# Moving transfers in the last stage of a two-layer attention kernel: order, size and issuing engine

## The chip, the cores and the metric

The kernel runs on one core of a Trainium2 chip. The metric is the device time of one execution in microseconds (us); less is better. The core has a matrix engine (TensorE, PE in the profile), VectorE (DVE), ScalarE (ACT), GpSimd (POOL), and SyncE (SP), which here only issues transfers. All transfers run on the core's 16 DMA engines.

## The reference

Two layers run one after the other on 8 batch elements. The first is a transformer layer (layer norm, causal self-attention, cross-attention, MLP) on 8 x 256 x 512. The second, which the change is in, is a style attention: per element and for 16 heads of 16 channels and 512 positions it takes the softmax-weighted mean and standard deviation of the values and applies them to the normalised input.

```
q = Wq x + bq;  k = Wk kv + bk;  v = Wv kv + bv        # x, kv: 256 channels x 512 positions
attn = softmax over keys (q*scale . k, masked keys -inf) # per head, 512 x 512
mean = attn v;  ex2 = attn (v*v)
std  = sqrt(relu(ex2 - mean*mean))
out  = (instance_norm(x, mask) * std + mean) * mask
```

`x` of this stage is what the first layer left in DRAM (`x3`, "x" in the profile's names); `kv` is the context, `in_context`.

## The kernel before

All of it is written out by hand: each engine has its own program, engines meet at semaphores, and the order of the instructions on an engine is the order in the source. The first layer takes the span up to about 1225 us; from there on the style stage runs, `style_phase`.

The style stage works through the 8 elements in steps b = -1 to 7 (`step(b, ...)` on each engine). Step -1 only prepares element 0. In step b the attention of element b is finished, the queries, keys, values and row maxima of element b + 1 are made, the inputs of element b + 2 are loaded, and the results of element b - 1 are normalised and stored ("late" work). Steps 2 to 5 are a loop on SP, ScalarE, VectorE and GpSimd; on TensorE steps 1 to 6 are a loop. Each step has 16 s-steps (s = 0 to 15), and each s-step has two halves.

In a half s-step TensorE runs one rescoring (`rescore_pair`, L2129: keys times queries into `ps_s`), one scoring of the next element (`score_pair`, L2105, only for row maxima, which VectorE takes), and a part of the weighted sums (`weigh`, L2149, into `ps_m` and `ps_d`). ScalarE takes the exponential of `ps_s` (`exp_pair`, L1758), and the next rescoring waits for it, since `ps_s` has one buffer. At s = 0, 1, 8, 9 come projections of q and k (L2073), at s = 11 and 13 of v (L2086).

Scoring runs ahead by 10 s-steps: from s = 6 on, TensorE scores the first half of the next element's heads. It waits there for `stacked[0]` and `mask_placed`. Rescoring needs the row maxima: it waits for them at s = 0 (half 0 of the heads) and at s = 8 (half 1):

```
if s % 8 == 0 and i == 0:
    pe.wait_ge(max_placed[s // 8], 2 * DMA * (b + 1))
```

Partitions are changed over DRAM, and all of this is issued by SP, in the order of its `step`:

- `write_rows` writes q's or k's rows (768 KB: two copies of the rounded part, one of the rest) to `qk_rows`; `place_rows` reads them back into `q_stack` and `k_stack`, two reads of 384 KB each for q and for k, into 48 partitions each.
- `place_mask` puts the key mask's row into `k_stack`, 2 x 16 KB.
- `place_max` writes the maxima's 16 rows (32 KB, `max_rows`), waits for the landing, and reads them into `q_stack` (2 x 16 KB).
- `place_recips` writes the reciprocals of the softmax sums (`newton`, 128 partitions x 512, of which each 8th row is used) to `recip_rows`, waits for the landing, and reads them into `recip_b` with four reads that repeat each row 16 times (128 KB each).
- `move_moments` moves a group's sums from `raw` to `raw_mean` and `raw_second` (2 x 128 KB).
- `load_xc` loads the inputs of element b + 2 (512 KB of x and 512 KB of the context), `load_keep` its mask; `load_final` loads x again for the end, and `store` writes the result.

The source of a `recip_b` read is a view of four rows, each repeated (L1543 and L1544):

```
src = recip_rows.rearrange("(h x) t -> h x t", h=4)[:, 8 * g:8 * g + 1, :]
sp.dma_start(recip_b[row:row + 64, g // 2, :], src.to_broadcast([4, D, T])
```

VectorE's `keep_recips` ends the reciprocals at s = 4 and `split_max` the maxima at s = 6 and 14. At s = 8 to 11 the late work runs: VectorE's `scale` (waits for `recip_b`), ScalarE's `square_mean`, VectorE's `variance`, `normalise` and `clip`, and ScalarE's `root`, with two loads of activation tables around it.

Of the kernel before, what the change touches and what calls it, by code (L numbers as in the profile page):

```python
# [40 lines left out]
def counted_to(engine, value):  # L41

    return value if isinstance(value, int) else engine.to_reg(value)
# [1241 lines left out]
def style_phase(nc, x_in, context, keep, out, wq, wk, wv, b_stack, minus_lo, bv):  # L1285
# [26 lines left out]
    def has_max(s, kind):  # L1312
        return s in MAXES and (kind == "mid" or (MAXES[s] == 1) == (kind == "last"))
# [24 lines left out]
    with ExitStack() as ctx:  # L1338
# [13 lines left out]
        max_rows = nc.dram_tensor(f"{name}_max_rows", [2, 2 * HT, T], F32).ap()  # L1352
        recip_rows = nc.dram_tensor(f"{name}_recip_rows", [P, T], F32).ap()

# [88 lines left out]
        with nc.Block() as block:  # L1443

            @block.sync
            def _(sp):
                def load_xc(b, kind):
                    if not (isinstance(b, int) and b < 1):
                        n_split = counted_to(sp, 2 * (b - 1) + kind + 1)
                        sp.wait_ge(ident_made, 1)  # L1450
                        sp.wait_ge(xc_lo_made, n_split)
                    sp.dma_start(xc[:, kind, :, :], (x_v, c_v)[kind][b]).then_inc(xc_loaded[kind], DMA)

                def load_keep(b):
                    sp.dma_start(keep_u8[:, :], keep[b]).then_inc(keep_loaded, DMA)
# [74 lines left out]
                def place_recips(b):  # L1530

                    n_placed = counted_to(sp, GROUPS * DMA * b)
                    n_written = counted_to(sp, DMA * (b + 1))
                    n_made = counted_to(sp, b + 1)
                    sp.wait_ge(ident_made, 1)
                    sp.wait_ge(recips_made, n_made)
                    if not (isinstance(b, int) and b < 1):
                        sp.wait_ge(recips_placed, n_placed)
                    sp.dma_start(recip_rows, newton[:, :]).then_inc(recips_written, DMA)
                    sp.wait_ge(recips_written, n_written)  # L1540
                    for g in range(GROUPS):
                        row = 64 * (g % 2)
                        src = recip_rows.rearrange("(h x) t -> h x t", h=4)[:, 8 * g:8 * g + 1, :]  # L1543
                        sp.dma_start(recip_b[row:row + 64, g // 2, :], src.to_broadcast([4, D, T])  # L1544
                                     ).then_inc(recips_placed, DMA)
# [33 lines left out]
                def step(b, par, first=False, second=False, tail=0):  # L1579
                    pre = isinstance(b, int) and b < 0  # L1580
                    late = not (pre or first)
                    if late:
                        move_moments(b - 1, 2)
                    if tail < 2:
                        write_rows(b, 0, 0)
                    if late:
                        move_moments(b - 1, 3)
                    if tail < 2:
                        write_rows(b, 0, 1)
                        for kind in range(2):  # L1590
                            place_rows(b, par, 0, kind)
                        place_mask(b, par)
                    if late:
                        place_recips(b - 1)
                    if tail < 1:
                        load_xc(b + 2, 0)
                        load_xc(b + 2, 1)
                        load_keep(b + 2)
                    if not pre:
# [8 lines left out]
                    if tail < 2:  # L1608
                        for kind in range(2):
                            place_rows(b, par, 1, kind)  # L1610
                        place_max(b, par, 0)
                    if late:
# [11 lines left out]
                step(B - 1, 1, tail=2)  # L1624
                move_moments(B - 1, 2)
                move_moments(B - 1, 3)
# [111 lines left out]
            def _(act):  # L1738
# [9 lines left out]
                def copy_max(b, s):  # L1748
                    act.wait_ge(turn_filled, turn(b, (s, "max")) + 1)
                    nc.scalar.activation(max_hi[:, :], ps_a[0:2 * HT, half_of(b, (s, "max")), 0, :], ACT.Copy  # L1750
                                         ).then_inc(max_hi_made, 1)

                def exp_pair(b, s, i, first=False):
                    hg, m = s // 2, s % 2
# [50 lines left out]

                def step(b, par, kind="mid", first=False, second=False):
                    late = kind != "pre" and not first
                    for s in range(STEPS):
                        if kind != "pre":
                            exp_pair(b, s, 0, first)  # L1810
                        if has_max(s, kind):
                            copy_max(b, s)
# [9 lines left out]
                        if late:  # L1822
# [5 lines left out]
                            if s in (4, 6, 7, 8):  # L1828
                                sums(b - 1, (4, 6, 7, 8).index(s), second)
                            if s == 9:  # L1830
                                square_mean(b - 1, second)
# [6 lines left out]
                with act.Fori(1, (B - 2) // 2) as i:  # L1838
                    step(2 * i, 0)
                    step(2 * i + 1, 1)  # L1840
                step(B - 2, 0)
                step(B - 1, 1, "last")
                copy_raw(B - 1, GROUPS - 1)
# [9 lines left out]
            def _(dve):  # L1853
# [145 lines left out]
                def step(b, par, kind="mid", first=False, second=False, tail=0):  # L1999
                    late = kind != "pre" and not first  # L2000
                    for s in range(STEPS):
# [8 lines left out]
                        if s == 8 and late:  # L2010
                            scale(b - 1, 0, second)
                        if s == 10 and late:
                            clip(b - 1)
# [19 lines left out]
                        if s == 8 and late:  # L2033
                            scale(b - 1, 1)
                        if s == 9 and late:
                            variance(b - 1)
                        if s == 10 and late:
                            normalise(b - 1)

# [264 lines left out]
```

## Time and profile before

| | |
|---|---|
| time, median of 3 runs | 1972.96 us (1970.65 to 1975.96) |
| time of the profiled execution | 1974.92 us |
| its span, first to last instruction | 1973.1 us |
| busy: PE, DVE, ACT, POOL | 1635.2 us (83%), 1163.4 (59%), 970.1 (49%), 328.6 (17%) |
| chain that ended last: PE, DMA, ACT, issue | 16%, 9%, 4%, 3% of the span |
| of the chain: `style_max_rows<-style_max_row` | 3% |
| of the chain: `style_recip_rows<-style_newton` | 2% |
| transfers of queue q1 (issued by SP) | 137444 packets, 187.08 MB |

The span is what the rows are measured in, from the first instruction; the execution's own time has 1.8 us around it. Busy shares are means over both layers. The chain is the work that ended last, followed back from the end; a line of it is time that something else waited for. A timeline's bracket gives the idle time of the engine in front of an instruction, and what ended it.

### The profile page before, as it was taken

The page shows a single profiled execution, that of the slowest core. Times are in us where ns is not written, and L with a number is a line of the kernel's source. Part 1 is how long each engine was busy: PE and PEld are TensorE (multiplying, and loading weights), DVE is VectorE, ACT ScalarE, POOL GpSimd, SP SyncE. Part 2 cuts the span into 40 slices and gives each one's busy share as a digit, 9 for nine tenths or more (in the row PEclk, how much of TensorE's full clock was granted, in tenths as well). Part 3 has the DMA queues.
Part 4 walks back from the last instruction along what each step waited for, and adds up shares of the span by engine and source line. Part 5 has one row for each costly group of instructions (what it writes and reads, how often), then busy time and mean ns, then how long its engine had stood idle before and what let it go on. Part 6 is the DMA issues. An engine that isn't in the chain of part 4 may idle for free. (4 is left out here: it accounts for less than half of the span.)

```text
span 1973.1 us, 32750 instructions
## 1 busy us (share of the span) xinstructions
PE 1635.2 (83%) x11072; PEld 1118.6 (57%) x11072; DVE 1163.4 (59%) x2295; ACT 970.1 (49%) x2059; POOL 328.6 (17%) x338
## 2 busy tenths in 40 slices
PE   5888899878888888689999997289797877879882
PEld 4777777667777777578888886133232222323320
DVE  5777777778777777642222221376576665767641
ACT  3666666656666666521111111035565554656573
POOL 3011111111111111122121221001021120302111
PEclk9999999999999999789999999569898988989996
DMA  6334444644444445320000001554465445555311
GB/s 197 70 96 101 99 105 107 165 104 126 117 114 115 115 116 152 106 80 33 33 33 32 32 22 59 129 115 106 109 163 124 124 104 126 136 129 134 95 51 60
DMA packets 140668, 199.13 MB, mean 101 GB/s; under 512 B 20508, under 2 KB 72356, under 8 KB 140548
## 3 DMA queue, kind: packets, MB, share of 16 engines
q1 hardware_dynamic: 137444, 187.08, 37.0%
q0 software_dynamic: 3104, 10.49, 1.8%
q8 instruction: 70, 1.15, 0.3%
q14 instruction: 50, 0.41, 0.1%
HBM read 93.75 MB, written 44.56 MB: 70 GB/s over the span
## 5 line engine op out<-in xcount | busy, mean ns | idle before, releaser
L1894 DVE TENSOR_REDUCE style_mx<-style_ps_a 128x2 f32<-128x1024 f32 x256 | 309.7, 1222 | 108.6 <-PE style_ps_a L2105 107.7
L1758 ACT ACTIVATE style_probs<-style_ps_s 128x1024 f32<-128x1024 f32 x256 | 261.8, 1023 | 195.4 <-PE style_ps_s L2129 194.4
L455 ACT ACTIVATE attn_sc<-attn_sc,attn_neg_max 128x256 f32<-128x256 f32 x512 | 254.2, 501 | 78.2 <-DVE attn_neg_max L613 77.0
L613 DVE CUSTOM_DVE_ANT_0 attn_sc<-attn_sc,attn_mask_add 128x256 f32<-128x256 f32 x512 | 210.9, 467 | 18.4 <-DVE attn_sc L602 0.2
L2129 PEld LDWEIGHTS style_ps_s<-style_q_stack,style_k_stack 51*128 51x128 f32 x512 | 50.3, 192 | 292.7 <-ACT style_probs L1758 191.2
L1166 DVE TENSOR_TENSOR mlp_g_lo<-mlp_g,mlp_g_hi 128x512 fp32r<-128x512 f32 x64 | 50.5, 788 | 277.0 <-POOL mlp_g_hi L1063 277.0
L465 ACT ACTIVATE attn_probs_t<-attn_ps_t 128x1024 f32<-128x1024 f32 x128 | 130.9, 1022 | 160.5 <-PE attn_ps_t L822 160.3
L2129 PE MATMUL style_ps_s<-style_q_stack,style_k_stack 51*128 51x512 f32 x512 | 135.2, 524 | 83.7 <-DMA style_q_stack<-style_max_rows 49.5
L602 DVE TENSOR_TENSOR attn_sc<-attn_ps_s,attn_mask_mul 128x1024 f32<-128x1024 f32 x128 | 155.5, 1215 | 82.6 <-PE attn_ps_s L810 60.0
L1119 ACT ACTIVATE mlp_g<-mlp_ps_h,mlp_b_col 128x256 f32<-128x256 f32 x128 | 53.8, 472 | 297.4 <-PE mlp_ps_h L1223 297.4
L822 PE MATMUL attn_ps_t<-attn_ident,attn_sc 128*128 128x128 f32 x1024 | 137.2, 278 | 18.1 <-ACT attn_probs_t L465 18.1
L2149 PE MATMUL style_ps_m<-style_probs,style_vv 128*32 128x512 f32 x1024 | 147.7, 651 | 0.0
L1223 PE MATMUL mlp_ps_h<-mlp_y_hi,mlp_w_hi 128*128 128x256 f32 x512 | 146.8, 287 | 0.0
L1223 PE MATMUL mlp_ps_h<-mlp_y_hi,mlp_w_lo 128*128 128x256 f32 x512 | 145.4, 284 | 0.0
L1223 PE MATMUL mlp_ps_h<-mlp_y_lo,mlp_w_hi 128*128 128x256 f32 x512 | 145.1, 283 | 0.0
L2105 PE MATMUL style_ps_a<-style_k_stack,style_q_stack 49*128 49x512 f32 x512 | 114.0, 441 | 37.2 <-DMA style_k_stack<-style_key_row 24.7
L2149 PE MATMUL style_ps_d<-style_probs,style_place 128*32 128x512 f32 x1024 | 141.7, 626 | 0.0
L739 PE MATMUL attn_ps_p<-attn_y_hi,attn_w_hi 128*128 128x256 f32 x384 | 116.1, 302 | 28.5 <-ACT attn_x_ln L434 13.8
L822 PEld LDWEIGHTS attn_ps_t<-attn_ident,attn_sc 128*128 128x128 f32 x1024 | 118.2, 144 | 20.1 <-issue 20.1
L739 PE MATMUL attn_ps_p<-attn_y_hi,attn_w_lo 128*128 128x256 f32 x384 | 111.9, 291 | 0.0
L739 PE MATMUL attn_ps_p<-attn_y_lo,attn_w_hi 128*128 128x256 f32 x384 | 111.6, 291 | 0.0
L810 PE MATMUL attn_ps_s<-attn_k_stack,attn_q_stack 96*128 96x256 f32 x512 | 88.9, 297 | 20.6 <-DVE attn_sc L602 20.3
(175 smaller groups left out, 3480.7 us busy)
## 6 DMA issues: line engine op xcount, KB each, us to landing
attn_q_stack<-attn_qk_hi SPq DMA_DIRECT2D x256, 64.0 KB, 2.1
style_qk_rows<-style_qk_hi SPq DMA_DIRECT2D x32, 512.0 KB, 2.9
attn_k_stack<-attn_qk_hi SPq DMA_DIRECT2D x240, 64.0 KB, 2.0
style_q_stack<-style_qk_rows SPq DMA_DIRECT2D x32, 384.0 KB, 6.9
style_k_stack<-style_qk_rows SPq DMA_DIRECT2D x32, 384.0 KB, 9.5
attn_q_stack<-attn_qk_lo SPq DMA_DIRECT2D x128, 64.0 KB, 2.0
x<-attn_x_res SPq DMA_DIRECT2D x16, 512.0 KB, 3.0
style_qk_rows<-style_qk_lo SPq DMA_DIRECT2D x32, 256.0 KB, 3.6
```

Of the source, the lines that this page charges most:

```text
L455: nc.scalar.activation(sc[:, u % NS, h, t, :], sc[:, u % NS, h, t, :], ACT.Exp, bias=neg_max[:, u % NS, h, t:t + 1], scale=-1.0, accum_out ...
L465: nc.scalar.activation(probs_t[:, grp % 2, 2 * (u % 2):2 * (u % 2) + 2, :, :], ps_t[:, :, :, :], ACT.Copy).then_inc(probs_made, 1)
L602: nc.vector.tensor_tensor(sc[:, s, :, :, :].rearrange("p h t k -> p h (t k)"), ps_s[:, :, :, :].rearrange("p h t k -> p h (t k)"), mask_mu ...
L613: nc.vector.tensor_tensor_reduce(out=sc[:, s, h, t, :], in0=sc[:, s, h, t, :], in1=mask_add[:, t, :], scale=-1.0, scalar=3e38, op0=ALU.add ...
L739: ins = nc.tensor.matmul(out, l_slice(lhs[a], k), r_slice(rhs[w], k), start=(n == 0), stop=(n == 3 * steps - 1))
L822: ins = nc.tensor.transpose(ps_t[:, h, k, t * P:t * P + P], sc[:, u % NS, h, t, k * P:k * P + P], ident[:, :])
L1223: ins = nc.tensor.matmul(ps_h[:, m % 2, i, :], w[c][:, k, col:col + P], a[par][:, k, :], start=(n == 0), stop=(n == 3 * KT - 1))
L1758: nc.scalar.activation(probs[:, hg % 2, 2 * m:2 * m + 2, i, :], ps_s[:, :, :], ACT.Exp, scale=SCALE).then_inc(exped, 1)
L1894: nc.vector.tensor_reduce(mx[:, 2 * (m % 2) + i, m // 2 % 4::4], ps_a[:, half_of(b, key), :, :], axis=AX.X, op=ALU.max).then_inc(turn_read, 1)
L2105: ins = nc.tensor.matmul(ps_a[:, half_of(b, key), e, :], q_stack[64 * e:64 * e + K_SCORE, p, j, t * P:t * P + P], k_stack[64 * e:64 * e + ...
L2129: ins = nc.tensor.matmul(ps_s[:, e, :], k_stack[64 * e:64 * e + K_MAX, par, j, col:col + P], q_stack[64 * e:64 * e + K_MAX, par, j, :], st ...
L2149: ins = nc.tensor.matmul((ps_m, ps_d)[is_sum][2 * D * h:2 * D * h + 2 * D, :], lhs, probs[:, hg % 2, h, i, :], start=(half == 0 and i == 0 ...
```

## The change

It reorders SP's program in the style stage, writes 16 rows of reciprocals in place of 128, and gives `load_xc` to ScalarE:

- `place_mask` and `load_keep` come first in SP's step. 
- `recip_rows` has 16 rows; `newton[::8, :]` is written, and the `recip_b` reads take their rows from it. Their sizes and shapes stay.
- `move_moments(b, 2)` moves from the head of the next step to the end of step b, in front of `place_max(b, par, 0)`.
- ScalarE issues the loads of x and of the context between the two exponentials of s = 2 and s = 4, with a wait for the split of the element before (`xc_lo_made`). SP no longer issues them.
- `square_mean` on ScalarE goes from s = 9 to s = 10. On VectorE `normalise` goes from s = 10 to s = 9, `variance` from 9 to 10, and `clip` from 10 to 11.

```diff
--- before.py
+++ after.py
@@ -1350,7 +1350,7 @@
 
         qk_rows = nc.dram_tensor(f"{name}_qk_rows", [2, 2, P, 3, T], F32).ap()
         max_rows = nc.dram_tensor(f"{name}_max_rows", [2, 2 * HT, T], F32).ap()
-        recip_rows = nc.dram_tensor(f"{name}_recip_rows", [P, T], F32).ap()
+        recip_rows = nc.dram_tensor(f"{name}_recip_rows", [NH, T], F32).ap()
 
         w_hi = sb("w_hi", [P, 2, CT, C], F32R)
         w_lo = sb("w_lo", [P, 2, CT, C], F32R)
@@ -1445,10 +1445,6 @@
             @block.sync
             def _(sp):
                 def load_xc(b, kind):
-                    if not (isinstance(b, int) and b < 1):
-                        n_split = counted_to(sp, 2 * (b - 1) + kind + 1)
-                        sp.wait_ge(ident_made, 1)
-                        sp.wait_ge(xc_lo_made, n_split)
                     sp.dma_start(xc[:, kind, :, :], (x_v, c_v)[kind][b]).then_inc(xc_loaded[kind], DMA)
 
                 def load_keep(b):
@@ -1536,11 +1532,11 @@
                     sp.wait_ge(recips_made, n_made)
                     if not (isinstance(b, int) and b < 1):
                         sp.wait_ge(recips_placed, n_placed)
-                    sp.dma_start(recip_rows, newton[:, :]).then_inc(recips_written, DMA)
+                    sp.dma_start(recip_rows, newton[::8, :]).then_inc(recips_written, DMA)
                     sp.wait_ge(recips_written, n_written)
                     for g in range(GROUPS):
                         row = 64 * (g % 2)
-                        src = recip_rows.rearrange("(h x) t -> h x t", h=4)[:, 8 * g:8 * g + 1, :]
+                        src = recip_rows.rearrange("(h x) t -> h x t", h=4)[:, g:g + 1, :]
                         sp.dma_start(recip_b[row:row + 64, g // 2, :], src.to_broadcast([4, D, T])
                                      ).then_inc(recips_placed, DMA)
 
@@ -1579,9 +1575,10 @@
                 def step(b, par, first=False, second=False, tail=0):
                     pre = isinstance(b, int) and b < 0
                     late = not (pre or first)
-                    if late:
-                        move_moments(b - 1, 2)
                     if tail < 2:
+                        place_mask(b, par)
+                        if tail < 1:
+                            load_keep(b + 2)
                         write_rows(b, 0, 0)
                     if late:
                         move_moments(b - 1, 3)
@@ -1589,13 +1586,8 @@
                         write_rows(b, 0, 1)
                         for kind in range(2):
                             place_rows(b, par, 0, kind)
-                        place_mask(b, par)
                     if late:
                         place_recips(b - 1)
-                    if tail < 1:
-                        load_xc(b + 2, 0)
-                        load_xc(b + 2, 1)
-                        load_keep(b + 2)
                     if not pre:
                         place_max(b, par, 1)
                     if not pre:
@@ -1608,6 +1600,9 @@
                     if tail < 2:
                         for kind in range(2):
                             place_rows(b, par, 1, kind)
+                    if not pre:
+                        move_moments(b, 2)
+                    if tail < 2:
                         place_max(b, par, 0)
                     if late:
                         store(b - 1)
@@ -1622,7 +1617,6 @@
                     step(2 * i + 1, 1)
                 step(B - 2, 0, tail=1)
                 step(B - 1, 1, tail=2)
-                move_moments(B - 1, 2)
                 move_moments(B - 1, 3)
                 place_recips(B - 1)
                 store(B - 1)
@@ -1750,6 +1744,10 @@
                     nc.scalar.activation(max_hi[:, :], ps_a[0:2 * HT, half_of(b, (s, "max")), 0, :], ACT.Copy
                                          ).then_inc(max_hi_made, 1)
 
+                def load_xc(b, kind):
+                    act.wait_ge(xc_lo_made, 2 * (b - 1) + kind + 1)
+                    nc.scalar.dma_start(xc[:, kind, :, :], (x_v, c_v)[kind][b]).then_inc(xc_loaded[kind], DMA)
+
                 def exp_pair(b, s, i, first=False):
                     hg, m = s // 2, s % 2
                     act.wait_ge(rescored, PAIRS * b + 2 * s + i + 1)
@@ -1803,11 +1801,13 @@
                 nc.scalar.preload_act_table_set(EXP_AND_LN)
                 act.wait_ge(consts_loaded, NCONST * DMA)
 
-                def step(b, par, kind="mid", first=False, second=False):
+                def step(b, par, kind="mid", first=False, second=False, tail=0):
                     late = kind != "pre" and not first
                     for s in range(STEPS):
                         if kind != "pre":
                             exp_pair(b, s, 0, first)
+                        if s in (2, 4) and tail < 1:
+                            load_xc(b + 2, s // 2 - 1)
                         if has_max(s, kind):
                             copy_max(b, s)
                         if s == 1 and late:
@@ -1827,7 +1827,7 @@
                                 rough_recip(b - 1)
                             if s in (4, 6, 7, 8):
                                 sums(b - 1, (4, 6, 7, 8).index(s), second)
-                            if s == 9:
+                            if s == 10:
                                 square_mean(b - 1, second)
                             if s == 11:
                                 root(b - 1)
@@ -1838,8 +1838,8 @@
                 with act.Fori(1, (B - 2) // 2) as i:
                     step(2 * i, 0)
                     step(2 * i + 1, 1)
-                step(B - 2, 0)
-                step(B - 1, 1, "last")
+                step(B - 2, 0, tail=1)
+                step(B - 1, 1, "last", tail=2)
                 copy_raw(B - 1, GROUPS - 1)
                 copy_den(B - 1)
                 take_log(B - 1)
@@ -2009,7 +2009,7 @@
                             keep_recips(b - 1)
                         if s == 8 and late:
                             scale(b - 1, 0, second)
-                        if s == 10 and late:
+                        if s == 11 and late:
                             clip(b - 1)
                         if s == 12 and tail < 1:
                             split_xc(b + 2, 0)
@@ -2033,9 +2033,9 @@
                         if s == 8 and late:
                             scale(b - 1, 1)
                         if s == 9 and late:
+                            normalise(b - 1)
+                        if s == 10 and late:
                             variance(b - 1)
-                        if s == 10 and late:
-                            normalise(b - 1)
 
                 step(-1, 1, "pre")
                 step(0, 0, first=True)
```

## Rows read from the trace of the kernel before

**Rows 1.** The page's fifth part: one costly group, its busy and idle time.
```profile
L2129 PE MATMUL style_ps_s<-style_q_stack,style_k_stack 51*128 51x512 f32 x512 | 135.2, 524 | 83.7 <-DMA style_q_stack<-style_max_rows 49.5
```

**Rows 2.** Timeline of TensorE: start us, us, instruction, idle time before it and releaser.
```profile
1420.20 0.80 PE L2129 MATMUL style_ps_s<-style_q_stack,style_k_stack 51*128 51x512 f32 x2 [7.75 <-DMA style_q_stack<-style_max_rows]
...
1571.23 0.49 PE L2105 MATMUL style_ps_a<-style_k_stack,style_q_stack 49*128 49x512 f32 x2 [1.24 <-DMA style_k_stack<-style_key_row]
...
1586.34 0.80 PE L2129 MATMUL style_ps_s<-style_q_stack,style_k_stack 51*128 51x512 f32 x2 [8.08 <-DMA style_q_stack<-style_max_rows]
...
1592.35 0.50 PE L2073 MATMUL style_ps_a<-style_xc_hi,style_w_hi 128*128 128x512 f32 x1
...
1755.14 0.80 PE L2129 MATMUL style_ps_s<-style_q_stack,style_k_stack 51*128 51x512 f32 x2 [8.91 <-DMA style_q_stack<-style_max_rows]
...
1833.00 0.80 PE L2129 MATMUL style_ps_s<-style_q_stack,style_k_stack 51*128 51x512 f32 x2 [3.87 <-DMA style_q_stack<-style_max_rows]
...
1838.57 0.50 PE L2073 MATMUL style_ps_a<-style_xc_hi,style_w_hi 128*128 128x512 f32 x1
```

**Rows 3.** Timeline of SP's DMA queue: start us, us of issuing, line, what.
```profile
1404.08 2.29 SPq L1544 DMA_DIRECT2D style_recip_b<-style_recip_rows  x4
...
1556.80 0.37 SPq L1466 DMA_DIRECT2D style_qk_rows<-style_qk_hi  x1
...
1560.75 0.79 SPq L1482 DMA_DIRECT2D style_k_stack<-style_qk_rows  x2
...
1571.42 2.28 SPq L1544 DMA_DIRECT2D style_recip_b<-style_recip_rows  x4
...
1573.95 0.41 SPq L1452 DMA_DIRECT2D style_xc<-x  x1
...
1739.31 2.29 SPq L1544 DMA_DIRECT2D style_recip_b<-style_recip_rows  x4
...
1820.82 2.27 SPq L1544 DMA_DIRECT2D style_recip_b<-style_recip_rows  x4
```

**Rows 4.** The chain of work that ended last: start us, us, what.
```profile
1302.97 1.55 DMA style_max_rows<-style_max_row
...
1565.53 5.87 DMA style_recip_rows<-style_newton
...
1575.61 8.24 DMA style_max_rows<-style_max_row
...
1823.49 7.10 DMA style_max_rows<-style_max_row
...
1948.33 2.03 DMA style_recip_rows<-style_newton
...
1952.17 6.30 DMA style_recip_b<-style_recip_rows
```

**Rows 5.** Busy time in stretches; the last two columns are DMA share and GB/s.
```profile
1558.00:1560.00 2.00, 2.00 (x18) 0.61 (x20) 1.81 (x2) 1.97 (x3) 0.00 (x0) 1.00 1.03 334
...
1562.00:1570.00 8.00, 8.00 (x58) 2.01 (x50) 7.14 (x8) 5.88 (x8) 0.00 (x0) 1.00 1.07 158
...
1577.00:1581.00 4.00, 1.25 (x12) 0.16 (x8) 1.23 (x1) 1.63 (x3) 0.00 (x0) 1.00 0.94 259
...
1952.00:1957.00 5.00, 0.00 (x0) 0.00 (x0) 0.00 (x0) 0.00 (x0) 0.00 (x0) 0.50 0.24 91
```

**Rows 6.** Timeline of ScalarE in step 3, the exponentials of s=2.
```profile
1556.33 1.02 ACT L1758 ACTIVATE style_probs<-style_ps_s 128x1024 f32<-128x1024 f32 x1
...
1557.95 1.02 ACT L1758 ACTIVATE style_probs<-style_ps_s 128x1024 f32<-128x1024 f32 x1 [0.60 <-PE style_ps_s L2129]
```

**Rows 7.** Timeline of TensorE in steps -1 and 0, and at step 3's s=10.
```profile
1268.39 1.22 PE L2105 MATMUL style_ps_a<-style_k_stack,style_q_stack 49*128 49x512 f32 x4 [16.63 <-DMA style_k_stack<-style_key_row]
...
1334.64 0.49 PE L2105 MATMUL style_ps_a<-style_k_stack,style_q_stack 49*128 49x512 f32 x2 [2.42 <-DMA style_k_stack<-style_qk_rows]
...
1602.36 0.50 PE L2129 MATMUL style_ps_s<-style_q_stack,style_k_stack 51*128 51x512 f32 x2 [0.97 <-ACT style_probs L1758]
```

## The prediction

> **What bounds the kernel now.** The page's fifth part comes first: of TensorE's idle time in front of the rescoring matmuls (L2129) most ends with a transfer, the maxima's rows going into `q_stack` [rows 1]. TensorE's timeline gives the place. In step 3 it stops 8.08 us in front of the rescoring of s=8 and restarts at 1586.34; steps 1 and 5 show 7.75 and 8.91 [rows 2]. A smaller stop of 1.24 us is at s=6, where the scores need the next element's stacked rows and mask [rows 2]. So once in a step a DMA, not an engine, sets the time.
>
> SP's timeline and the chain then say what that DMA is late for [rows 3, 4]. In step 3 SP issues k's rows (1556.80), stacks them (1560.75), issues the mask's two rows and writes the reciprocals; this write takes 5.87 us and lands at 1571.40. SP then issues four `recip_b` reads from 1571.42 and the two input loads from 1573.95. The maxima's write, issued at 1575.61, takes 8.24 us. The same shape of write takes 1.55 us with nothing ahead of it [rows 4], so about 6.7 us of it is queue.
>
> Step 6 is the kernel's own experiment: it loads no inputs. Its maxima's write still takes 7.10 us, and TensorE still stops 3.87 us [rows 2, 4]. What is left in front there is `recip_b`. Alone, at the kernel's end, those four reads land 6.30 us after the last is issued [rows 4], and the 16 DMA engines are then 0.24 busy, that is four of them, at 91 GB/s [rows 5]. The change doesn't touch these reads. The loads are thus only part of the stop.
>
> **The change, part by part.** I measure from the landing of the reciprocals (where `recip_b` is first issued) to TensorE's restart. In steps 1 to 5 it is 16.12, 15.44, 14.92, 15.86 and 15.83 us, mean 15.63; in step 6, without loads, 12.18 (1833.00 less 1820.82) [rows 2, 3], where the first, the third and the last of the five stand.
>
> (a) Loads out of this stretch: 12.18 - 15.63 = -3.45 us in each of steps 1 to 5.
>
> (b) Restart: the first matmuls after the stop take 0.80 us where the same take 0.50 later, and from restart to the next projection it is 6.01 us in step 3 and 5.57 after step 6's shorter stop [rows 2]: -0.4. Below it is 0, if the stop stays as long.
>
> (c) 16 rows of reciprocals in place of 128: 32 KB for 256 KB. In quiet the two sizes take 1.55 and 2.03 us [rows 4]; behind other rows the 224 KB saved are worth up to 0.7 us, at the 334 GB/s of the other row writes [rows 5]. I take -0.6. The mask's two issues go to the step's head, where SP otherwise waits for q's rows; the 32 KB that they free behind the stacked rows are 0.2 us at 158 GB/s [rows 5], 0.8 if a quarter of the engines carries them, or 0 where others fill the place; taken as -0.3. Together -0.9 where reciprocals are on the path, -0.3 in steps -1 and 0, where only the mask is.
>
> (d) The same loads, now from ScalarE at s=2 and s=4. s=2's first exponential starts at 1556.33 [rows 6], so the load of x comes out with the write of k's rows (1556.80) and that of the context two s-steps later, in the middle of the stacking; in step -1, where ScalarE has no exponentials, both come out at once, with the row writes. Here everything is behind them: the stacked rows, then the reciprocals, `recip_b`, the maxima. Call L what the two loads together add to the landing of the stacked rows. The engines are fully busy there: 1.03 at 334 GB/s while rows are written, 1.07 at 158 GB/s during stacking [rows 5]. In the stretch where the loads run now (1577 to 1581) the engines take 0.94 x 4.00 = 3.76 us for about 1.04 MB, the size of both loads; so 3.8 us is L if nothing overlaps. But stacking moves 158 GB/s where loads move 259: its engines are mostly waiting for something else, and a second stream may fit in. So L is 0 from below. I take x in full (1.9, since the row writes leave no rate to spare) and half for the context (0.9): L = 2.8.
>
> What it costs to issue them: each is one more instruction between two exponentials, about the 0.4 us that SP takes for it [rows 3], against 0.60 of idle time between them [rows 6]; and until s=8 ScalarE waits for the DMA anyway: 0. The new waits of ScalarE are for splits made in the step before, and the exponentials are queued behind them: 0. SP's mask now waits at the head for the last rescoring of the step before, with q's rows behind it; that is done by then: 0. The third group's moments move ahead of the other half of the maxima; their copy is ScalarE's at s=13, the maxima's at s=14, so the queue is free again: 0, at most the 1.1 us that its two issues take.
>
> (e) The square of the mean moves from behind s=9's projection to s=10, the variance and clip with it. Now it costs TensorE 0.97 us at s=10 [rows 7]. After, it delays s=11's exponential, and the clip comes later for the root. I count -0.3, between -0.9 and 0.
>
> **Sum.** Steps 1 to 5: L - 3.45 - 0.4 - 0.9 - 0.3 = L - 5.05 each. Steps -1 and 0 also load, but their loads now stand behind the stacked rows and in nobody's way, while TensorE does wait for these rows (16.63 and 2.42 us idle [rows 7]): L - 0.3 each, a loss. Step 6: -0.9 - 0.3 = -1.2. Step 7 stacks nothing: -0.45 for its smaller write, -0.3. The last write: -0.5. Total 7L - 28.3; with L = 2.8 it is 19.6 - 28.3 = -8.7 us. The profiled execution took 1974.92 us (span 1973.1), so 1966.2 by its own time; the median of the runs is 1972.96, 2.0 lower, and by it I predict 1964.3. With 7L - 28.3 the change breaks even at L = 4.0.
>
> What is late next: at s=6 TensorE waits L - 0.3 longer, some 3.7 us for 1.24, and at s=8 still about 4, for `recip_b`.
>
> **Rivals.** *The loads hide.* L between 0 and 1.5: the second stream runs in the waits of the stacking. For it: 158 GB/s at full busy share. Against it: the row writes at 334. At L = 0 it is 1972.96 - 28.3 = 1944.7.
>
> *The loads are paid in full.* L about 3.8: the DMA work ahead of the maxima is the same as before, only in another order, and the gain is the small write and mask against two losses in steps -1 and 0: 7 x 3.8 - 28.3 = -1.7, 1971.3. For it: busy shares of 1.03 and 1.07. The Trainium skill says this outright (DMA: Bandwidth & Descriptors, "Issuing engines are not separate DMA queues"): transfers started by several engines run on the same 16 DMA engines and interleave, and a second issuer saves only issue time. By that rule alone the sum would be this 1971.3; the trace of before has one issuer in this stage and can't show it.
>
> *The loads go at the stacking's pace* (the slower side): if each descriptor, of whichever stream, waits as long as those of the stacking do, 1.04 MB at 158 GB/s is L = 6.6 in the stacked rows' landing: 7 x 6.6 - 28.3 = +17.9, 1990.9. It decides from L = 4.0 on. Against it: part of the loads runs ahead of the stacking, with the faster writes.
>
> **How the numbers follow.** Forecast (L 2.0 to 3.2, or 1958.7 to 1967.1) 0.42, loads hidden 0.25, paid in full 0.20, stacking's pace 0.13. About 0.3% (5.9 us) is what a measurement of this kernel can tell from no change: faster by more needs L under 3.2, slower L over 4.9. So faster 0.42 + 0.25, less 0.01 for mishaps, is 0.66; same 0.21; slower 0.13. The 8-in-10 range cuts off the last of the hidden case (below 1947) and the upper part of the pace case (above 1979).
>
> **What would show it.** The first matmul of s=6 in steps 1 to 5 should come about 3.7 us after TensorE went idle; the reciprocals should land about 1.9 us later after k's stacking than now; from their landing to the restart should be near 12.2 us; the stop at s=8 about 4 us. The maxima's write should still take over 5 us, behind `recip_b`. In steps -1 and 0 the scores should start some 2.5 us later. If s=6 shows no longer stop, L is near 0 and the time nearer 1945; if the stop at s=8 has gone altogether, my reading of `recip_b` is wrong. If s=6 waits over 5 us, the change is slower.

## The result, and the profile after

The change is faster: 1951.55 us (median of 4 runs, 1944.54 to 1954.22) against 1974.46 us before (4 runs beside them, 1970.65 to 1980.46). The ratio is 0.9876, 95% interval 0.9839 to 0.9912, so 17 to 32 us less by the interval, 22.9 by the medians. The forecast was 8.7 us less, 1964.3 us, in a range of 1947 to 1979. The direction was right, the forecast size a bit over a third of what came. The profiled execution took 1954.22 us, with a span of 1952.4. Its style stage begins 1.85 us earlier than in the profile of before (first projection at 1245.05 against 1246.90), and nothing in the first layer was changed; so in these two profiles the stage gained 18.8 us, and its steps are compared with each other.

The page's fifth part of the kernel after: the wait for the maxima in front of the rescoring has shrunk (49.5 us in [rows 1]), and the scoring now waits longer for the stacked rows.

```profile
L2129 PE MATMUL style_ps_s<-style_q_stack,style_k_stack 51*128 51x512 f32 x512 | 135.0, 524 | 56.7 <-DMA style_q_stack<-style_max_rows 27.2
...
L2105 PE MATMUL style_ps_a<-style_k_stack,style_q_stack 49*128 49x512 f32 x512 | 114.6, 444 | 44.3 <-DMA style_k_stack<-style_qk_rows 36.1
```

TensorE's timeline in step 3 and at the restart of step 6 (start us, us, instruction, idle time and its releaser):

```profile
1565.77 0.50 PE L2105 MATMUL style_ps_a<-style_k_stack,style_q_stack 49*128 49x512 f32 x2 [1.57 <-DMA style_k_stack<-style_qk_rows]
...
1578.14 0.80 PE L2129 MATMUL style_ps_s<-style_q_stack,style_k_stack 51*128 51x512 f32 x2 [3.82 <-DMA style_q_stack<-style_max_rows]
...
1583.89 0.50 PE L2073 MATMUL style_ps_a<-style_xc_hi,style_w_hi 128*128 128x512 f32 x1
...
1814.52 0.50 PE L2129 MATMUL style_ps_s<-style_q_stack,style_k_stack 51*128 51x512 f32 x2 [3.75 <-DMA style_q_stack<-style_max_rows]
```

Against [rows 2], step 3's stop at s=8 is 3.82 us in place of 8.08, and its stop at s=6 is 1.57 in place of 1.24. Over steps 1 to 5 the stop at s=8 is 3.94 us on average (4.58, 2.14, 3.82, 4.10, 5.04), and the one at s=6 is 2.17. From the restart to the next projection it is 5.75 us in step 3 (6.01 before); over steps 1 to 5 the means are 5.52 and 5.63. The mean stop at s=6 was 1.50 us before.

The queues of SP and ScalarE in the same step (start us, us of issuing, line, what):

```profile
1551.01 0.37 SPq L1462 DMA_DIRECT2D style_qk_rows<-style_qk_hi  x1
...
1557.09 0.79 SPq L1478 DMA_DIRECT2D style_k_stack<-style_qk_rows  x2
...
1566.82 2.31 SPq L1540 DMA_DIRECT2D style_recip_b<-style_recip_rows  x4
...
1569.32 0.41 SPq L1506 DMA_DIRECT2D style_max_rows<-style_max_row  x1
```

```profile
1550.13 0.38 ACTq L1749 DMA_DIRECT2D style_xc<-x  x1
1550.54 1.02 ACT L1756 ACTIVATE style_probs<-style_ps_s 128x1024 f32<-128x1024 f32 x1
...
1557.76 0.38 ACTq L1749 DMA_DIRECT2D style_xc<-in_context  x1
```

ScalarE issues x at 1550.13, in front of k's row write (1551.01), and the context at 1557.76, just behind k's stacking (1557.09). I use two stretches from here on. From k's row write to the landing of the reciprocals (the first `recip_b` issue) it is 15.81 us here and 14.62 in step 3 of before [rows 3]; over steps 1 to 5 the means are 16.17 and 14.95. From that landing to TensorE's restart it is 11.32 us here; the means are 11.40 and 15.63. So in each of these steps the change lost 1.2 us ahead of the landing and won 4.2 behind it.

The chain of the kernel after, and busy time in stretches of step 3 at the same distance from k's row write as in [rows 5], with one behind the landing:

```profile
1558.97 0.69 DVE style_newton L1939
...
1559.72 7.09 DMA style_recip_rows<-style_newton
...
1569.32 6.42 DMA style_max_rows<-style_max_row
...
1930.36 7.41 DMA style_recip_b<-style_recip_rows
```

```profile
1552.20:1554.20 2.00, 2.00 (x18) 0.61 (x20) 1.80 (x2) 1.97 (x3) 0.00 (x0) 1.00 1.03 364
...
1556.20:1564.20 8.00, 8.00 (x58) 2.01 (x50) 7.13 (x8) 5.89 (x8) 0.00 (x0) 1.00 1.06 179
...
1571.50:1574.50 3.00, 2.82 (x22) 0.61 (x20) 2.35 (x2) 2.36 (x3) 0.00 (x0) 1.00 0.26 99
```

The first two lines say what the reciprocals' write starts after: VectorE's last step of the reciprocals (`newton`), not SP's transfers ahead of it. In steps 1 to 5 of both kernels the write is issued 8.7 us behind k's row write, although SP issues k's stacking 5.8 us behind it in the mean now and 4.3 before. So the 1.2 us that were lost ahead of the landing lie in this write: from its issue to the landing it is 7.45 us in the mean, 6.23 before.

The maxima's write still takes 6.42 us (8.24 in [rows 4]), though no load is in front of it: the engines are a quarter busy (0.26 at 99 GB/s), as `recip_b` leaves them; alone, at the end, its reads land after 7.41 us (6.30 before). And with the loads in the stretch, the row writes and the stacking together move 364 and 179 GB/s, where before it was 334 and 158 [rows 5].

In steps -1 and 0 the stacked rows come later, as [rows 7] are to be compared with; the last line is the second rescoring of step 3's s=12, the next one that waits 0.5 us or more behind s=9:

```profile
1269.41 1.22 PE L2105 MATMUL style_ps_a<-style_k_stack,style_q_stack 49*128 49x512 f32 x4 [19.52 <-DMA style_k_stack<-style_qk_rows]
...
1335.33 0.79 PE L2105 MATMUL style_ps_a<-style_k_stack,style_q_stack 49*128 49x512 f32 x2 [4.09 <-DMA style_k_stack<-style_qk_rows]
...
1602.77 0.50 PE L2129 MATMUL style_ps_s<-style_q_stack,style_k_stack 51*128 51x512 f32 x2 [1.16 <-ACT style_probs L1756]
```

### The profile page after: what moved, and what is told of

Same layout as the page of the kernel before. It is cut to its first block and busy times, and to the rows that moved or that the text cites. A ratio compares the mean times of both kernels' runs of the same rounds, so it can differ in the third digit from the quotient of the medians.

```text
span 1952.4 us, 32742 instructions
## 1 busy us (share of the span) xinstructions
PE 1634.9 (84%) x11072; PEld 1117.9 (57%) x11072; DVE 1162.4 (60%) x2295; ACT 969.4 (50%) x2059; POOL 328.5 (17%) x338
## 5 line engine op out<-in xcount | busy, mean ns | idle before, releaser
L739 PE MATMUL attn_ps_p<-attn_y_hi,attn_w_hi 128*128 128x256 f32 x384 | 116.1, 302 | 27.8 <-ACT attn_x_ln L434 13.8
```

What stands on the lines that cost most here:

```text
L739: ins = nc.tensor.matmul(out, l_slice(lhs[a], k), r_slice(rhs[w], k), start=(n == 0), stop=(n == 3 * steps - 1))
```

## The experiments

All ratios are to the kernel before, run beside them on the same chip; each kernel was timed in five rounds.

**The loads alone.** The kernel before, with ScalarE issuing the loads.

```diff
+                        if s in (2, 4) and tail < 1:      # ScalarE, behind exp_pair(b, s, 0)
+                            load_xc(b + 2, s // 2 - 1)
...
-                        load_xc(b + 2, 0)                 # SP, behind place_recips(b - 1)
-                        load_xc(b + 2, 1)
```

> The kernel before, with one part of the change alone: the two input loads issued by ScalarE at s=2 and s=4. Theory A (the loads leave the stretch between the reciprocals and the restart, and are paid for in part in front of the stacked rows, L about 2 us): the landing of the reciprocals to the restart falls from 15.6 to about 12 us, the stretch from k's row write to the landing grows from 14.95 to about 17 us, steps -1 and 0 lose 2 us each; 5 x (2.1 - 3.7 - 0.4) + 2 x 2.1 = -5.8 us, ratio 0.997. Theory B (the gain of the change comes from the small parts, the loads only change places): ratio 1.000 or above. Theory C (the loads hide in the stacking, L near 0): 5 x -4.1 = -20 us, ratio 0.990.

Measured 0.9956 (0.9941 to 0.9971), 9.0 us less by the medians. Theory A in kind: from landing to restart it is 11.67 us on average (15.63 before), from the row write to the landing 17.45 (14.95). Theory A's 0.997 lies in the interval; theories B (no gain) and C (-20 us) fall. The stop at s=6 is longer than in the whole change, 3.16 us in step 3, and its releaser is the mask's row, behind the stacked rows:

```profile
1572.08 0.80 PE L2105 MATMUL style_ps_a<-style_k_stack,style_q_stack 49*128 49x512 f32 x2 [3.16 <-DMA style_k_stack<-style_key_row]
```

**All but the loads.** The kernel after, with the loads issued by SP behind the reciprocals, as before.

```diff
-                        if s in (2, 4) and tail < 1:
-                            load_xc(b + 2, s // 2 - 1)
...
+                    if tail < 1:                          # SP, behind place_recips(b - 1)
+                        load_xc(b + 2, 0)
+                        load_xc(b + 2, 1)
```

> The kernel after, but with the input loads issued by SP where they were before. Theory A: small write, mask and order together, 5 x -1.2 - 0.6 - 1.2 - 0.75 - 0.5 = -9 us, ratio 0.9954; the stop at s=8 stays near 8 us. Theory B: most of the change's gain, -20 us, ratio 0.990. Theory C: nearly nothing, ratio 0.998 to 1.000.

Measured 0.9937 (0.992 to 0.9954), 12.4 us less by the ratio, 10.9 by the medians: Theory A's ratio of 0.9954 is the very end of the interval, Theory B's 0.990 lies outside. The stop at s=8 stays, 8.09 us in step 3:

```profile
1586.23 0.79 PE L2134 MATMUL style_ps_s<-style_q_stack,style_k_stack 51*128 51x512 f32 x2 [8.09 <-DMA style_q_stack<-style_max_rows]
```

The row write to the landing is 14.22 us in the mean, 0.73 less than before (14.95), where the forecast had 0.9. Before is a long sample here: the run below that moves only ScalarE's and VectorE's late work, and nothing of SP, has 14.56. With the 8.7 us (0.9956) of the loads alone, the two parts add up to 21 of the change's 24.5 us, all by the ratios.

**The loads at s=8.** The kernel after, with both loads issued where the DMA engines have nothing to do.

```diff
-                        if s in (2, 4) and tail < 1:
-                            load_xc(b + 2, s // 2 - 1)
+                        if s == 8 and kind != "pre" and tail < 1:
+                            load_xc(b + 2, 0)
...
+                        if s == 8 and kind != "pre" and tail < 1:   # behind exp_pair(b, s, 1)
+                            load_xc(b + 2, 1)
...
+                        if s == 8 and kind == "pre":                # behind round_qk
+                            load_xc(b + 2, 0)
+                            load_xc(b + 2, 1)
```

> The kernel after, with ScalarE issuing the two loads at s=8, where the DMA engines stand idle, in place of s=2 and s=4. Theory A: L (about 2 us in seven steps) is saved, 14 us less than the kernel after, ratio to before 0.980; k's row write to the landing of the reciprocals falls from 16.2 to about 14.1 us. Theory C: L is near 0, so nothing is saved, ratio 0.9876 as after.

In step 3 of the kernel after, the DMA engines' share from 1578 to 1589, behind the stop at s=8, is 0.00. Measured 0.9821 (0.9798 to 0.9845), 10.9 us less than the kernel after by the two ratios; that difference is uncertain by some 9 us, by the widths of the two intervals. Theory A's 0.980 lies in the interval, Theory C's 0.9876 doesn't. From the row write to the landing it is 14.14 us in the mean, 2.03 less than in the kernel after. Measured at the reciprocals this is L, in place of my 2.8. At the stacked rows, where TensorE begins the scores of s=6, it is less: 14.23 us from the row write against 15.39, 1.16. In step -1 the scores start 21.07 us after the first projection (1262.60 less 1241.53), in the kernel after 24.36.

**x at s=2, the context at s=8, and the mirror.** Two runs that part L.

```diff
+                        if s == 2 and kind != "pre" and tail < 1:   # the first run; in the mirror s == 8
+                            load_xc(b + 2, 0)
+                        if s == 8 and kind != "pre" and tail < 1:   # the first run; in the mirror s == 4
+                            load_xc(b + 2, 1)
```

> The kernel after, with the load of x left at s=2 and the context's moved to s=8. Of what both loads cost (11 us between the kernel after and both loads at s=8) my forecast put two thirds on x, which runs with the row writes: then -4 us against the kernel after, ratio to before 0.9858, and k's row write to the landing of the reciprocals falls from 16.2 to about 15.5 us. Rival: the context, in the middle of the stacking, costs two thirds: -7 us, 0.984, and the stretch falls to about 14.8 us.

> The mirror of the run with x at s=2: the context's load stays at s=4 and the load of x goes to s=8. If the context, in the middle of the stacking, is what costs (x at s=2 cost 0.1% over both at s=8, with 14.1 us from k's row write to the landing of the reciprocals, as without loads): that stretch is about 16 us and the ratio to before 0.987, as after. If the cost comes from both loads together and neither alone: about 14.5 us and 0.983.

With x at s=2: 0.9831 (0.9814 to 0.9848), 8.9 us less than the kernel after, nearly all of what both loads at s=8 save. From the row write to the landing: 14.1 us in the mean, as with both loads at s=8. So the forecast's 0.9858 and 15.5 us fall, and by this stretch even the rival put too much on x. With the context at s=4: 0.9878 (0.9857 to 0.9898), as the kernel after, and 15.7 us. So x costs nothing at the landing, and the context alone costs about 1.5 of the 2.0 us. SP's queue in step 3 of the two, first x at s=2, then the mirror: k's row write, k's stacking, and the first read of the landed reciprocals.

```profile
1541.98 0.37 SPq L1462 DMA_DIRECT2D style_qk_rows<-style_qk_hi  x1
...
1548.09 0.79 SPq L1478 DMA_DIRECT2D style_k_stack<-style_qk_rows  x2
...
1555.18 2.31 SPq L1540 DMA_DIRECT2D style_recip_b<-style_recip_rows  x4
```

```profile
1540.97 0.37 SPq L1462 DMA_DIRECT2D style_qk_rows<-style_qk_hi  x1
...
1544.86 0.79 SPq L1478 DMA_DIRECT2D style_k_stack<-style_qk_rows  x2
...
1556.18 2.31 SPq L1540 DMA_DIRECT2D style_recip_b<-style_recip_rows  x4
```

With x, k's stacking is issued 6.1 us behind its row write, without it 3.9 (in the mean 5.9 and 4.2); yet the reciprocals land after 13.2 us and not after 15.2. So x does delay k's rows, but SP then has to wait for VectorE's reciprocals: in steps 1 to 5 of both runs their write is issued 8.7 us behind k's row write, and SP's delay by x ends inside this wait. The context's falls on the write itself. From its issue to the landing it takes 5.41 us in the mean with x at s=2 and 5.42 with both loads at s=8, but 6.97 with the context at s=4 and 7.45 in the kernel after.

**recip_b on 16 engines.** The kernel after, with the reciprocals' rows in DRAM in the order of the groups and twice, so that two reads with 16 rows as the source's outer dimension fill `recip_b`. The second copy is a second write of 32 KB.

```diff
+                    for r in range(2):
+                        dst = recip_rows.rearrange("(g h r) t -> r h g t", g=GROUPS, h=4)[r]
+                        sp.dma_start(dst, newton[::8, :]).then_inc(recips_written, DMA)
...
+                    for a in range(2):
+                        src = recip_rows[NH * a:NH * a + NH, :].unsqueeze(1)
+                        sp.dma_start(recip_b[:, a, :], src.to_broadcast([NH, D // 2, T])
```

> The kernel after, with the reciprocals written to DRAM in another order and twice, and recip_b read in two transfers whose source has 16 rows as its outer dimension, in place of four with 4. Theory A (the maxima queue behind four engines that carry recip_b): the reads take about 2 us in place of 6 to 7, the maxima's write after them falls from 6 to 7 us to about 2, the stop at s=8 (3.9 us) and the slow restart behind it (2.3) go, in six steps: -37 us against the kernel after, ratio to before 0.969. Rival (the maxima queue behind the stacked rows and the loads, recip_b is hidden): no change, 0.9876.

Measured 0.9709 (0.9687 to 0.973), 33 us less than the kernel after by the two ratios; the expected 0.969 lies in the interval, and the rival falls. At the kernel's end, with nothing else running, the reads now land 3.65 us after the last is issued (7.41 in the kernel after), and all engines carry them, 1.01 against 0.24 [rows 5]:

```profile
1890.66 3.65 DMA style_recip_b<-style_recip_rows
```

```profile
1892.00:1893.00 1.00, 0.00 (x0) 0.00 (x0) 0.00 (x0) 0.00 (x0) 0.00 (x0) 0.50 1.01 274
```

In step 3 the maxima's write is issued at 1555.45, and its read follows at 1558.41, 2.96 us later (7.10 in step 6 of before, without loads). Over steps 1 to 5 it is 2.61 us in the mean and 6.37 in the kernel after. The edit also has SP issue two reads in place of four, but that is little of it: the maxima's write comes 2.36 us behind the landing in the mean, in place of 2.67. In steps 3 and 4 TensorE doesn't stop at s=8 at all, in steps 1, 2, 5 and 6 for 0.6 to 1.4 us. What is left is the stop at s=6. In this step it is 3.02 us long, and matmuls behind it take 0.79 and 1.86 us where 0.50 and 1.06 are usual; the granted clock is 0.50, the lower of its two levels, from 1555 to 1557, and 1.00 up to the stop and again from 1559:

```profile
1552.81 0.50 PE L2106 MATMUL style_ps_a<-style_k_stack,style_q_stack 49*128 49x512 f32 x2 [3.02 <-DMA style_k_stack<-style_qk_rows]
...
1555.05 0.79 PE L2130 MATMUL style_ps_s<-style_q_stack,style_k_stack 51*128 51x512 f32 x2
1555.64 0.63 PE L2106 MATMUL style_ps_a<-style_k_stack,style_q_stack 49*128 49x512 f32 x2
1556.19 1.86 PE L2150 MATMUL style_ps_d<-style_probs,style_place 128*32 128x512 f32 x8
```

**Both: the loads at s=8 and recip_b on 16 engines.** The two edits above together.

> The kernel after, with the loads at s=8 and with recip_b read by 16 engines, both edits of the two experiments before. Theory A: with the stop at s=8 gone, what the loads still cost is the longer stop at s=6 (about 1 us in steps 1 to 5) and the late start in steps -1 and 0 (2.9 and 1.7): -8 to -9 us against recip_b on 16 engines alone, ratio to before 0.966. Rival: the idle stretch of the DMA engines behind s=8 existed only because of the stop, and without it the loads collide with the next rows: no gain, 0.971.

Measured 0.9609 (0.9591 to 0.9628), 1897.99 us: the fastest kernel of this study, 76 us under the kernel before and 53 under the change by the ratios. It beats the expected 0.966, and the rival of colliding loads falls. Against `recip_b` alone it wins 20 us, where 8 to 9 were expected. Up to step 1's wait at s=8 the two profiles differ by 5.9 us (161.47 from the first projection, against 167.35; 4.6 were expected), from there to step 6's by 13.8 (355.42 against 369.22), where the expectation had about 1 us a step. In this stretch TensorE's matmuls are busy 7.1 us less (328.21 against 335.34), at a granted clock of 0.99 in place of 0.97. No stop at s=6 is over 1.7 us in steps 1 to 6, and the matmuls behind it run at their usual 0.50 and 1.06:

```profile
1540.54 0.49 PE L2111 MATMUL style_ps_a<-style_k_stack,style_q_stack 49*128 49x512 f32 x2 [1.61 <-DMA style_k_stack<-style_qk_rows]
...
1542.49 0.50 PE L2135 MATMUL style_ps_s<-style_q_stack,style_k_stack 51*128 51x512 f32 x2
...
1543.17 1.06 PE L2155 MATMUL style_ps_d<-style_probs,style_place 128*32 128x512 f32 x8
```

**The small parts, one at a time.** Each on the kernel before: 16 rows of reciprocals; the square, variance, normalising and clip in their new s-steps; the mask's rows and its load first. Then the mask's rows behind the stacked rows again, in the kernel after.

```diff
-                    sp.dma_start(recip_rows, newton[:, :]).then_inc(recips_written, DMA)
+                    sp.dma_start(recip_rows, newton[::8, :]).then_inc(recips_written, DMA)
...
-                            if s == 9:
+                            if s == 10:
                                 square_mean(b - 1, second)
...
+                        place_mask(b, par)      # first on SP; in the last run behind place_rows again
```

> The kernel before, with 16 rows of reciprocals written in place of 128, alone. Forecast: 0.6 us in each of steps 1 to 6, 0.45 and 0.5 at the end, -4.5 us, ratio 0.9977. Rival: the landing is set by what is ahead in the queue and not by the write's own size: 1.000.

> The kernel before, with only the square, the variance, the normalising and the clip moved to the s-steps that the change gives them. Forecast: -0.3 us in seven steps, -2 us, ratio 0.999; the 0.97 us of idle time in front of s=10's second rescoring goes, and 0.65 comes back at s=11. Other end: nothing comes back, -0.9 in seven steps, 0.997.

> The kernel before, with the mask's rows and the mask's load at the head of SP's step, alone. Forecast: 0.3 us in each of eight steps, -2.4 us, ratio 0.9988. By difference of the runs so far (all but the loads -12.4 us, less the small write's 2.4 and the order's 4.1) it should be -6 us, 0.997, with the stop at s=6 shorter by about 0.7 us. Rival: the mask's rows are hidden behind the stacked rows, 1.000.

> The kernel after, with the mask's rows behind the stacked rows in SP's order as before. If the mask costs more once the loads share the engines with it: the stop at s=6 grows from 2.2 to about 3.5 us as in the run of the loads alone, +6 to +8 us against the kernel after, ratio to before 0.991. If it costs the forecast's 0.3 us in each step whatever runs beside it: +2.4 us, 0.9888.

The rows: 0.9988 (0.9977 to 1.0), 2.4 us; the forecast's 4.5 and the rival's nothing are the two ends of the interval, so it doesn't decide between them. The order: 0.9979 (0.9962 to 0.9995), 4.1 us, twice the forecast's 2, which still lies in the interval. The mask: 0.9987 (0.9972 to 1.0002), 2.6 us as forecast, but not clear of nothing; the 0.997 by difference falls just outside. The mean stop at s=6 with the mask first is 0.99 us in place of 1.50. The move of the third group's moments was not tried alone.

In the kernel after, with the mask late: 0.9908 (0.9884 to 0.9932), 6.3 us over the kernel after by the two ratios. But the two intervals overlap, and the two profiled executions lie 0.5 us apart (1954.67 and 1954.22), so it isn't shown that the mask's place is worth more here. What the timeline shows is the stop at s=6: 3.19 us in the mean, against 2.17, and 3.89 in step 3, where it ends with the mask's row:

```profile
1565.61 0.49 PE L2105 MATMUL style_ps_a<-style_k_stack,style_q_stack 49*128 49x512 f32 x2 [3.89 <-DMA style_k_stack<-style_key_row]
```

For the order, the idle 0.97 us in front of s=10's second rescoring [rows 7] is gone in steps 1 to 6, and the wait at s=12 shows how little comes back (1.04 us before, 1.16 now, in step 3):

```profile
1605.89 0.50 PE L2129 MATMUL style_ps_s<-style_q_stack,style_k_stack 51*128 51x512 f32 x2 [1.16 <-ACT style_probs L1758]
```

## Why the prediction was right in direction and short in size

**The stop and its cause: right.** That the maxima queue behind `recip_b` and that the change leaves this in place was read from step 6 and from the 0.24 of the quiet end. The kernel after still stops 3.94 us in the mean (forecast "about 4"), its maxima's write still takes over 5 us, and `recip_b` on 16 engines removes most of the stop.

**(a), -3.45 us: mis-sized, -4.23 measured.** The base was a single row, step 6 of before, 12.18 us. Of the eleven kernels here that read `recip_b` in four parts, this is the longest: the others have 10.18 to 11.81 us for this stretch of step 6, where none of them has a load. One step of one execution was at the long end, and five steps counted its error, 3.9 us in all.

**(d), L: mis-sized by as much, and in the wrong place.** I took 2.8 us, x in full and the context by half, 0.8 too much in each of five steps. Measured at the reciprocals, L is 2.03 (16.17 less 14.14); in the loads alone, with the mask behind the stacked rows, the same stretch grew by 2.50. The parts were the wrong way round: x costs nothing at the landing, the context 1.5 alone. My charge for x was near what it does to k's rows: k's stacking is issued 1.6 us later with it (5.9 against 4.2 behind the row write). What I left out is that the reciprocals' write doesn't follow the stacking but waits for VectorE, so that this delay had time to end. The sign I gave, reciprocals 1.9 us later after k's stacking, failed: in the mean they land 10.38 us after it, 10.63 before. So did the stop at s=6, which I had at 3.7 us: it grew from 1.50 to 2.17 in the mean.

The Trainium skill (DMA: Bandwidth & Descriptors, "Issuing engines are not separate DMA queues") says that transfers started by several engines interleave on the same 16 DMA engines, and that a second issuer saves only issue time; the prediction took this as loads that are paid in full, L = 3.8. That both streams share the engines agrees with the context's cost of 1.5 us; that both are paid in full doesn't, since L is 2.03. With the loads among them, the row writes and the stacking move 364 and 179 GB/s at a share of 1.03 and 1.06, where alone it was 334 and 158 [rows 5]: a full busy share was not yet the full rate.

**(c), -0.9 us: its parts can't be told apart.** All but the loads shortens the stretch by 0.73 against before, but by 0.34 against the run of the order alone, which changes nothing in it. By time, rows and mask alone gave 2.4 and 2.6 us (forecast 4.5 and 2.4), neither clear of nothing.

**(e), -0.3 us: too small in the trace.** I had 0.65 us come back at s=11; at s=12 it was 0.1 to 0.2. So most of the 0.97 is saved, in steps 1 to 6: 4.1 us in all by time (1.0 to 7.5), where I had 2.1.

**(b): next to nothing; steps -1 and 0: right.** The restart gained 0.26 us in step 3, but 0.11 in the mean (forecast 0.4). The stops in steps -1 and 0 grew by 2.9 and 1.7 us (forecast 2.5 each), a real loss inside the gain: the loads at s=8 take the 2.9 away.

**The sum.** TensorE's restarts at s=8 divide the stage. Up to step 1's, the kernel after takes 0.5 us longer (173.83 for 173.30); from there to step 5's it gains 14.1 (320.89 for 334.94), to step 6's 3.1 (74.75 for 77.86), to step 7's 2.3 (67.09 for 69.36). That is 18.9, and the stage's own difference is 18.8. In the longest of these pieces TensorE's idle time fell by 18.9 us, but its matmuls were busy 4.8 us more (278.80 for 273.98). Most of that is between the restarts of steps 2 and 3, at a granted clock of 0.89 (0.92 before); my sum has no such term, and with one execution of each it stays open whether it belongs to the change. For step 7, which has neither loads nor stacking, I had 0.75 us. Of its 2.3, 0.74 is a shorter stop at s=8 (2.17 for 2.91), 0.85 is (e) in the second half of step 6 (TensorE's waits for ScalarE's exponentials, 2.12 for 2.97), and the rest is shorter matmuls.

So the sum was short because (a), L and (e) were small in the same direction. That the time fell in the range is partly luck: put into 7L - 28.3, the measured -22.9 us gives L = 0.8, the "loads hide" case, while the runs put L at 2.0. By the time alone the wrong rival would have been taken for the cause.

## What to carry to other kernels

Look for what stays in the queue when the visible culprit goes: here a step without the loads still stopped for half as long (3.87 us of 8.08), and repairing the broadcast read that runs on four engines, together with loads moved to a stretch where the engines stand idle, was worth more than twice the change itself. A busy share near 1.0 is not a rate (here it went with 158 to 364 GB/s). And before charging a second stream's delay to the end of the chain, ask what waits for the delayed transfer: x's delay of k's rows cost nothing, as the next link waited for VectorE. Price a base stretch from several profiles or steps, since one sample goes into the sum as many times as there are steps.

## What was not expected of the hardware

ScalarE's transfer was issued at 1550.13, before the exponential that stands ahead of it in the program had begun (1550.54): in this row the issue didn't wait for the engine's own work in front of it. And the write of the reciprocals, an eighth of its old size, landed about 1.0 us after the scores of s=6 had begun in four of five steps of the kernel after, and in every step from 1 to 5 of the run with the context at s=4, but within about 0.2 us of it with both loads at s=8 or back on SP. The context's cost thus lies mostly between the stacked rows and the reciprocals; by what mechanism a load on another queue holds up a 32 KB write there stays open.
